# Attention with v stationary, reordered groups, and the second LayerNorm's normalisation moved to ScalarE

### What does this kernel compute?

```python
h = relu(layernorm(x))                                    # x: 64 x 128 tokens x 128
q, k, v = split(h @ W_qkv)                                # 4 heads of 32
scores = einsum('bhid,bhjd->bhij', q, k) / sqrt(32) + where(adj == 0, -inf, 0)
x = x + einsum('bhij,bhjd->bhid', softmax(scores), v)     # heads put side by side
h = relu(layernorm(x))
h = relu(adj @ (h @ Wg0 + bg0))
h = relu(adj @ (h @ Wg1 + bg1))
for p in (1, 2, 3, 4):                                    # LSTM over windows of p tokens
    last = lstm_p(windows(h, p))                          # last hidden state of each window
    h[:, p-1::p] = last
x = x + h
```

### What was edited?

The product of the probabilities and v has v (32 columns) as the stationary operand and the transposed probabilities (128 columns) as the moving one, so that it comes out transposed, a head in each quarter of the partitions. The sums come from a second set of products with a matrix `pick` whose one column of ones puts batch b's sums into row b of the quarter. ScalarE reads both, TensorE transposes them back, and VectorE scales, adds and takes the statistics for two batch elements at a time. ScalarE normalises and clips in one operation for each batch element, with 1/sigma as its scale and -mean/sigma as its bias; the first mix takes adj unscaled. Three small VectorE jobs go to GpSimd: the low part of group 1's hT, the bias sum and the parts of bg. The value product of group 1 goes to another bank and later in the order; the orders of ScalarE and TensorE change as shown. Declarations of tiles and semaphores are left out.

```diff
+        V_BANK = (PRE_V, S0[0] + 3)
...
-            for g in range(GROUPS):
-                g_.memset(v_ext[g][:], 1.0).then_inc(v_ones, 1)
+            g_.memset(pick[:], 0.0).then_inc(pick_zeroed, 1)
+            pool.wait_ge(pick_zeroed, 1)
+            for b in range(GB):
+                g_.memset(pick[:, b * (PART + 1):b * (PART + 1) + 1], 1.0).then_inc(pick_ready, 1)
...
-            def scale_adj(g, half):
-
-                pool.wait_ge(rstd_ready[1], 2 * g + half + 1)
-                for b in pair(half):
-                    l = g_.tensor_scalar(adj_r[g][:, b, :], adjT, rstd[:, 1, g, b:b + 1], 1.0, ALU.mult, ALU.mult)
-                l.then_inc(adj_r_ready[g][half], 1)
-
             for g in range(GROUPS):
                 for half in range(2):
                     rsqrt(0, g, half)
 
-            pool.wait_ge(lstm_w_loaded[0], 16)
-            for p in range(SPLIT):
+            def split_w(p):
                 g_.tensor_scalar(W_hi[:, p], W_lstm[:, 0, p], 1.0, 1.0, ALU.mult, ALU.mult).then_inc(w_hi_ready, 1)
                 pool.wait_ge(w_hi_ready, p + 1)
                 g_.tensor_tensor(W_lo[:, p], W_lstm[:, 0, p], W_hi[:, p].bitcast(F32), ALU.subtract)\
                     .then_inc(w_ready, 1)
+
+            pool.wait_ge(lstm_w_loaded[0], 16)
+            split_w(0)
+            pool.wait_ge(hT_ready, 2)
+            g_.tensor_tensor(hT_lo[1][:], hT[1][:], hT_hi[1][:].bitcast(F32), ALU.subtract).then_inc(hT_lo_ready, 1)
+
+            end = slice(2 * PART, ROWS)
+            pool.wait_ge(bg_loaded, 16 * ROWS // PART)
+            g_.tensor_copy(bg_parts[:], bg_rows[:]).then_inc(bg_hi, 1)
+            pool.wait_ge(bg_hi, 1)
+            g_.tensor_tensor(bg_parts[end], bg_rows[end], bg_parts[end].bitcast(F32), ALU.subtract)\
+                .then_inc(bg_ready, 1)
+            pool.wait_ge(bg_ready, 1)
+            pool.wait_ge(bias_loaded, 16)
+            g_.tensor_tensor(bias[:], lstm_b_sb[:, 0], lstm_b_sb[:, 1], ALU.add).then_inc(bias_summed, 1)
+            pool.wait_ge(bias_summed, 1)
+            g_.tensor_scalar(half_bias[:], bias[:], 0.5, 1.0, ALU.mult, ALU.mult).then_inc(bias_ready, 1)
+            split_w(1)
...
+            def read_oT(g):
+                read(oT[g][:], ps[:, S0[g], :], oT_done, g + 1, oT_ready)
+                read(dT[g][:], ps[:, S0[g] + 1, 0:N], dT_done, g + 1, dT_ready)
 
...
+            def normalize_2(g, half):
+
+                act.wait_ge(shift_2_ready, 2 * g + half + 1)
+                for b in pair(half):
+                    l = a_.activation(hn2[g][:, b, :], X[:, g * GB + b, :], ACT.Relu, bias=shift_2[:, g, b:b + 1],
+                                      scale=rstd[:, 1, g, b:b + 1])
+                l.then_inc(hn2_ready, 1)
+
...
             read_v(0)
-            exp(0, 0)
             read_q(1)
             read_k(1)
-            read_v(1)
+            exp(0, 0)
+            read_probT(0, 0)
             exp(0, 1)
-            read_probT(0, 0)
             read_probT(0, 1)
             exp(1, 0)
+            read_oT(0)
+            read_probT(1, 0)
             exp(1, 1)
-            read_probT(1, 0)
+            read_v(1)
             read_probT(1, 1)
+            normalize_2(0, 0)
+            read_oT(1)
+            normalize_2(0, 1)
 
             for stage in (graph_u1, graph_h1, graph_u2, graph_H):
                 for half in range(2):
                     stage(0, half)
+                if stage is graph_h1:
+                    normalize_2(1, 0)
+                if stage is graph_u2:
+                    normalize_2(1, 1)
...
-            def attend(g, half):
-
-                pe.wait_ge(probT_ready, 2 * g + half + 1)
-                for h in heads_of(half):
-                    for b in range(GB):
-                        c = (b * HEADS + h) * VC
-                        l = mm(ps[:, S0[g] + h, b * PV:(b + 1) * PV], probT[g][:, h, b * N:(b + 1) * N],
-                               v_ext[g][:, c:c + PV], start=True, stop=True)
-                l.then_inc(att_done, 1)
+            def attend(g):
+
+                pe.wait_ge(probT_ready, 2 * g + 2)
+                for b in range(GB):
+                    at = slice(b * N, (b + 1) * N)
+                    for h in range(HEADS):
+                        l = mm(ps[h * HD:(h + 1) * HD, S0[g], at], v_sb[g][:, b * D + h * HD:b * D + (h + 1) * HD],
+                               probT[g][:, h, at], start=True, stop=True)
+                l.then_inc(oT_done, 1)
+                pe.wait_ge(pick_ready, GB)
+                for b in range(GB):
+                    for h in range(HEADS):
+                        l = mm(ps[h * HD:(h + 1) * HD, S0[g] + 1, 0:N], pick[:, b * PART:(b + 1) * PART],
+                               probT[g][:, h, b * N:(b + 1) * N], start=b == 0, stop=b == GB - 1)
+                l.then_inc(dT_done, 1)
+
+            def attend_back(g):
+
+                pe.wait_ge(oT_ready, g + 1)
+                transposed(ps[:, S0[g] + 2, :], batches(oT[g])).then_inc(o_done, 1)
+                pe.wait_ge(dT_ready, g + 1)
+                nc.tensor.transpose(ps[:, S0[g] + 1, P:2 * P], dT[g][:], ident[:]).then_inc(d_done, 1)
 
             def mix_1(g, half):
 
-                pe.wait_ge(hn2_ready, g + 1)
-                pe.wait_ge(adj_r_ready[g][half], 1)
+                pe.wait_ge(hn2_ready, 2 * g + half + 1)
                 for n, b in enumerate(pair(half)):
-                    l = mm(mixed_bank(g, half)[:, n * D:(n + 1) * D], hn2[g][:, b, :], adj_r[g][:, b, :],
+                    l = mm(mixed_bank(g, half)[:, n * D:(n + 1) * D], hn2[g][:, b, :], adjT,
                            start=True, stop=True)
...
             project(1)
+            pe.wait_ge(hT_ready, 2)
+            put_mask(1, 0)
             pe.wait_ge(v_ready, 1)
+            put_mask(1, 3)
+            pe.wait_ge(q_ready, 2)
+            put_mask(1, 1)
+            pe.wait_ge(k_ready, 2)
+            put_mask(1, 2)
+            scores(1)
+            transpose_prob(0, 0)
+            transpose_prob(0, 1)
+            attend(0)
+            transpose_prob(1, 0)
+            attend_back(0)
             value(1)
-            transpose_prob(0, 0)
-            pe.wait_ge(q_ready, 2)
-            put_mask(1, 0)
-            pe.wait_ge(k_ready, 2)
+            transpose_prob(1, 1)
             pe.wait_ge(v_ready, 2)
-            put_mask(1, 1)
-            scores(1)
-            transpose_prob(0, 1)
-            attend(0, 0)
-            transpose_prob(1, 0)
-            attend(0, 1)
-            transpose_prob(1, 1)
-            attend(1, 0)
-            attend(1, 1)
+            attend(1)
+            attend_back(1)
...
-            def normalize_2(g):
-
-                for b in range(GB):
-                    l = v_.tensor_scalar(hn2[g][:, b, :], X[:, g * GB + b, :], mv[:, 1, g, b, 0:1], 0.0,
-                                         ALU.subtract, ALU.max)
-                l.then_inc(hn2_ready, 1)
-
-            def scale_adj(g, half):
-
+            def mean_to_shift(g, half):
+
+                at = slice(pair(half).start, pair(half).stop)
                 dve.wait_ge(rstd_ready[1], 2 * g + half + 1)
-                for b in pair(half):
-                    l = v_.tensor_scalar(adj_r[g][:, b, :], adjT, rstd[:, 1, g, b:b + 1], None, ALU.mult)
-                l.then_inc(adj_r_ready[g][half], 1)
+                v_.scalar_tensor_tensor(shift_2[:, g, at], mv[:, 1, g, at, 0], -1.0, rstd[:, 1, g, at],
+                                        ALU.mult, ALU.mult).then_inc(shift_2_ready, 1)
...
+            def row_sums(g):
+
+                dve.wait_ge(d_done, g + 1)
+                v_.reciprocal(rec[g].rearrange("p b h -> p h b"),
+                              ps[:, S0[g] + 1, P:2 * P].rearrange("p (h r) -> p h r", h=HEADS)[:, :, 0:GB])\
+                    .then_inc(rec_ready, 1)
+                dve.wait_ge(o_done, g + 1)
+                dve.wait_ge(rec_ready, g + 1)
+
             def scale_att(g, half):
 
-                n = 2 * g + half + 1
-                b = S0[g] + half * HALF
-                av = ps[:, b:b + HALF, 0:GB * PV].rearrange("p h (b c) -> p h b c", b=GB)
-                r = half_of(rec[g], half)
-                dve.wait_ge(att_done, n)
-                v_.reciprocal(r, av[:, :, :, HD]).then_inc(rec_ready, 1)
-                dve.wait_ge(rec_ready, n)
-                v_.tensor_tensor(att[g].rearrange("p b h d -> p h b d")[:, half * HALF:(half + 1) * HALF],
-                                 av[:, :, :, 0:HD], r.unsqueeze(3).to_broadcast([P, HALF, GB, HD]), ALU.mult)\
-                    .then_inc(att_ready, 1)
+                at = slice(pair(half).start, pair(half).stop)
+                v_.tensor_tensor(att[g][:, at].rearrange("p b h d -> p (b h) d"),
+                                 part(ps[:, S0[g] + 2, :], half).rearrange("p (c d) -> p c d", d=HD),
+                                 rec[g][:, at].rearrange("p b h -> p (b h)").unsqueeze(2).to_broadcast(
```

(84 more changed lines are left out.)

### What does the profiler show before the change?

How to read it: one execution, slowest core, us unless ns; L and a number is a source line. 1 busy time by engine, 2 the same in 40 slices (tenths; PEclk the granted TensorE clock), 3 DMA queues, 4 the chain that set the end, 5 groups by cost and what they waited for, 6 DMA issues and landing times.

```text
span 85.8 us, 1560 instructions; the slowest of 8 cores (83.9 to 85.8 us)
## 1 busy us (share of the span) xinstructions
PE 75.3 (88%) x570; PEld 65.0 (76%) x570; DVE 56.8 (66%) x171; ACT 52.5 (61%) x135; POOL 21.6 (25%) x43
## 2 busy tenths in 40 slices
PE   2968997959987998999999999999999969999900
PEld 1313556845977998989979989999999959999800
DVE  2009984999499699992285565676566675775670
ACT  2401238249573741566797959776977758877730
POOL 6505199800000028060005050000000398200030
PEclk9999999999999999999999999999999999999995
DMA  0969993000000000000000000000000002200001
GB/s 0 160 222 273 273 243 152 8 0 4 0 0 0 0 8 0 0 0 0 0 4 0 0 0 8 0 0 0 0 0 0 8 0 92 92 0 0 0 25 37
DMA packets 1884, 3.44 MB, mean 40 GB/s; under 512 B 339, under 2 KB 1494, under 8 KB 1750
## 3 DMA queue, kind: packets, MB, share of 16 engines
q1 hardware_dynamic: 1590, 3.03, 13.1%
q10 hardware_dynamic: 288, 0.33, 1.1%
HBM read 2.84 MB, written 0.52 MB: 39 GB/s over the span
## 4 chain that ended last, share of the span: by engine, by line
PE 48%; DVE 25%; ACT 11%; DMA 6%; POOL 5%; issue 2%
PE ps L574 12%; PE ps L641 10%; DMA X<-x_in 6%; PE ps L471 4%; POOL rstd L302 3%; ACT tanh_c L399 3%; DVE stats L731 3%; PE ps L587 3%; DVE prob L786 3%; DVE rmax L784 3%; PE ps L593 3%; PE ps L588 3%; ACT prob L375 2%; PE ps L559 2%; DVE xn L755 2%; PE ps L551 2%
## 5 line engine op out<-in xcount | busy, mean ns | idle before, releaser
L574 PE MATMUL ps<-H,W_lstm 128*128 128x128 f32 (+2 forms) x116 | 18.2, 301 | 0.8 <-DVE H L846 0.8
L574 PEld LDWEIGHTS ps<-H,W_lstm 128*128 128x128 f32 x116 | 15.9, 191 | 1.5 <-DVE H L846 1.0
L641 PE MATMUL ps<-h,W_lstm 128*128 128x128 f32 (+2 forms) x96 | 15.4, 304 | 0.0
L641 PEld LDWEIGHTS ps<-h,W_lstm 128*128 128x128 f32 x96 | 13.5, 191 | 0.3
L399 ACT ACTIVATE tanh_c<-cell 128x256 f32<-128x256 f32 (+2 forms) x22 | 7.9, 357 | 6.9 <-DVE cell L838 4.2
L302 POOL TENSOR_TENSOR rstd<-veps,minus_half 128x2 f32<-128x2 f32 x8 | 5.9, 758 | 23.2 <-DVE veps L744 23.2
L393 ACT ACTIVATE gate_i<-ps,half_bias 128x256 f32<-128x256 f32 (+2 forms) x22 | 8.9, 407 | 2.4 <-PE ps L641 1.3
L393 ACT ACTIVATE gate_o<-ps,half_bias 128x256 f32<-128x256 f32 (+2 forms) x22 | 9.3, 421 | 0.0
L393 ACT ACTIVATE gate_g<-ps,bias 128x256 f32<-128x256 f32 (+2 forms) x22 | 9.0, 409 | 0.0
L653 PE MATMUL ps<-warm_bf 128*128 128x512 bf16 x20 | 6.7, 492 | 2.2 <-DVE ones L859 1.6
L339 POOL TENSOR_SCALAR prob<-H 128x128 f32<-128x128 f32 x7 | 2.3, 324 | 25.4 <-DVE H L846 25.4
(11 more groups left out here) (97 smaller groups left out, 148.2 us busy)
## 6 DMA issues: line engine op xcount, KB each, us to landing
W_lstm<-WihT_in SPq DMA_DIRECT2D x1, 1024.0 KB, 8.0
W_lstm<-WhhT_in SPq DMA_DIRECT2D x1, 768.0 KB, 10.3
out<-prob SPq DMA_DIRECT2D x2, 192.0 KB, 1.9
X<-x_in SPq DMA_DIRECT2D x1, 256.0 KB, 6.2
wqkv<-W_qkv_in ACTq DMA_DIRECT2D x1, 192.0 KB, 6.0
X<-x_in ACTq DMA_DIRECT2D x1, 128.0 KB, 5.7
X<-x_in SPq DMA_DIRECT2D x1, 128.0 KB, 5.5
adj_both<-adj_in SPq DMA_DIRECT2D x1, 128.0 KB, 5.8
```

Source lines behind the costliest of these rows:

```text
L574: l = mm(as_tokens(gate_sums_of(it, gate), it), W_lstm[:, 0, it.p - 1, gate * P:(gate + 1) * P], tokens(it), start=True, stop=it.first)
L641: mm(gate_sums_of(it, gate), W_lstm[:, 1, it.p - 1, gate * P:(gate + 1) * P], before(h2, it), start=False, stop=True).then_inc(gate_sums, 1)
```

### What were the times without the change?

| what | value |
|---|---|
| median of 3 runs (lowest, highest) | 87.8 us (87.14, 88.36) |
| profiled execution: its time, its span on the slowest core | 87.89 us, 85.8 us |
| spans of the 8 cores | 83.9 to 85.8 us, granted clock 0.99 to 1.0 |
| busy: TensorE, VectorE, ScalarE, GpSimd | 75.3, 56.8, 52.5, 21.6 us |
| chain that ended last: TensorE, VectorE, ScalarE, DMA, GpSimd | 48%, 25%, 11%, 6%, 5% |
| exponential (L375), mean of 4 | 1060 ns |
| row maxima of the scores (L784), mean of 4 | 1220 ns |
| power for 1/sigma (L302), mean of 8 | 758 ns |

### Faster or slower?

New time over old: 1.082, so slower.

The changed kernel takes 95.72 us (median of 4 runs, 94.67 to 96.82) against 88.08 us before (median of 4): a ratio of 1.082, 95% interval 1.068 to 1.096. By the medians it is slower by 7.6 us. Ratios and intervals are formed from fast executions alone, medians from all, so the ratio stands a little nearer to 1 than the quotient of the medians.

What follows compares the result with a forecast made beforehand. The prediction took one chain through four engines, from exponential to scaled adj, to bound the kernel up to the mixes, with TensorE hardly idle afterwards. Losses of 1.1 and some 0.8 to 1.3 us, about 1.9 together, gave 89.7 us, range 87.0 to 92.3.

Steps and rivals of the forecast that it cites:

- Slower, because the chain through ScalarE gets longer: Attention of both groups: added ScalarE reads alternate strictly with exponentials, and a transpose back is added; slower given 0.51.
- about 1.1 us before each read of group 0's transposes: ScalarE in group 0's attention: after an exponential of 1.06 us it waits about 1.1 for transposes, then reads for 1.02.
- Narrow products overlap, so that 32 cost 2.0 to 2.3 us: TensorE, attention: 32 narrow products a group, four overlapping, cost 2.0 to 2.3 us in place of 3.71.
- the time would pass 95 us if they did not overlap: TensorE, attention: a case on the slow side, narrow products without overlap, total above 95 us; no chance of its own.
- The sum of 1.9 us: Whole kernel: 1.1 us lost at group 0's mixes plus some 0.8 to 1.3 new at group 1's, about 1.9.
- half a group's work on VectorE, given as 1.75 us: VectorE after the transpose back: a half costs 0.43 + 0.42 + 0.44 + about 0.4, given as 1.75 us.
- The mixes start 1.1 us later than before: TensorE, first mix: mix 2 of group 0 starts near 35.4 against 34.30, behind group 1's transpose back.
- ScalarE holds u2 back for group 1's shift, another 0.8 to 1.3 us: ScalarE, in order, reads u2 after group 1's shift: 36.77 becomes about 39.4, some 0.8 to 1.3 us newly lost.
- 0.4 us between the shift and the read of u2: ScalarE before linear 2 of group 0: group 1's shift at about 39.0, the read of u2 at about 39.4.

### Why was the prediction wrong?

The forecast was 89.7 us, within 87.0 to 92.3; the kernel takes 95.7 against 88.1. The main cause of the slowdown is TensorE's clock. The new attention makes TensorE and ScalarE wait for each other in turns, TensorE is thinly busy (1.21 of 4 us on one core), and the granted clock falls to its lower level, 0.50, for some 3 to 10 us on each core before the mixes, and on five of them once more around linear 2. With 25 filler products, which compute nothing, put into those waits and nothing else changed, the clock stayed at 1.0 through the attention and the graph layers on all eight cores of the profiled execution, and the time fell to 91.3 us: 4.2 of 7.6 us, against the kernel before on the same chip (4.0 us by the two ratios).

The Trainium skill, in its page "TensorE: Matmul & The Clock Gate", Part 1, has the slower rate as the default that activity lifts. The trace agrees: on core 0 the granted clock fell between two steps, with TensorE idle, and was back at 1.00 by 27 us, after TensorE had been busy without a gap since 23.9 us. The page's section on oscillation of the clock gate describes bursts of products shorter than the waits between them, each of which finds the clock down again. Core 0 shows such waits, 2.06 and 1.11 us with 1.09 us of transposes between, but those transposes still ran at full rate, and only the products behind the second wait found the clock down; on core 1 the same two waits brought no fall, and it came some 8 us later.

Step by step:

- *Slower, because the chain through ScalarE gets longer.* Right, and ScalarE's waits were nearly as laid out: the forecast had about 1.1 us before each read of group 0's transposes, and the trace shows 1.67 (TensorE was still at group 1's scores) and 1.18.
- *Narrow products overlap, so that 32 cost 2.0 to 2.3 us.* Right at full clock: 1.08 + 1.08 us, where the wide ones took 3.71. "TensorEngine Tiling (Array Packing)" of the Trainium skill states under Tiling Modes that tiles run independently; these products agree. At the lower clock they took 1.93 + 1.93 us on core 2. The forecast also said that the time would pass 95 us if they did not overlap. It did pass 95, but they overlap: the reason is the clock.
- *The sum of 1.9 us.* This is the step that failed. It has no term for the clock. Its own account has ScalarE read and take an exponential (1.02 + 1.06 us) between two steps of TensorE, thus some 2.1 us in which TensorE stands idle (2.06 measured), and it counted this only as delay of the next step, at durations measured at full clock. The missing term is 4.2 us. The sum also took the lower end of its own 0.8 to 1.3 us for the loss at linear 2, and half a group's work on VectorE, given as 1.75 us, adds up to 1.69; both are small beside it.
- *The mixes start 1.1 us later than before.* With the clock held, about right: the first mixes start 21.2 us behind the start of group 0's scores (12.30 to 33.52), against 19.6 and 20.5 for the two halves on core 0 before (31.92 and 32.79); the second half's, some 0.5 us in, are 1.2 us later.
- *ScalarE holds u2 back for group 1's shift, another 0.8 to 1.3 us.* The mechanism was right and the size short. With the clock held, linear 2 starts 26.8 us behind the scores (12.30 to 39.07) against 23.5 before (12.29 to 35.80), 3.3 us later, and the whole kernel is 3.4 us longer. The forecast left 0.4 us between the shift and the read of u2; the two normalisations that stand there took 0.88 us (482 ns each, overlapping a little), and two more pairs of 0.88 and 0.86 us stand before the mixes. The Trainium skill, in "ScalarE: Activation LUTs" under "What ACT_TABLE_LOAD costs", gives 186 ns + 0.833 ns a column + 93 ns for each operand that is a column of values; for 128 columns and two such operands that would be an estimate of 479 ns, which the trace bears out.
- *The jobs moved to GpSimd.* The forecast had no term for them, which was right on most cores. On the slowest core of the profiled execution GpSimd waited for the LSTM weights before it came to the low part of hT, and TensorE stood idle 1.9 us for it and lost the clock already at 18 us. In the execution profiled with fillers and the changed order together, the slowest core again had this wait (1.69 us) and this fall. What it adds to the median was not measured.

The two parts of the change are not additive: the attention part alone took 92.3 us, the LayerNorm part alone 88.7, each against 87.8, thus 5.3 us if added, and both together cost 7.6. The excess goes with the second fall of the clock, which neither part alone shows on any core. Moving ScalarE's two normalisations of group 1 behind the read of u2 removed that fall on all cores and gave back 2.4 us, but only 0.7 (not clear of the noise) where fillers held the clock. How the 3.4 us that remain at full clock divide between the attention's chain, ScalarE's order and the normalisations was not measured.

### What carries over to other kernels?

When work is taken off TensorE, price what its waits do to the rate of what is left. Follow its busy share stage by stage, and where it gets thin ahead of a critical stage, either keep another group's work between the steps, as the kernel before did, or put cheap products there, which gave back 4.2 us here. Two parts of a change can together bring about a fall of the clock that neither has alone, so they should be timed together as well as apart. An operation moved to an engine that works in order costs its own length, and its wait, in front of everything behind it.

### What did the runs show of the hardware that was not expected?

- The clock falls at different times on different cores: in one execution of the changed kernel the spans ran from 89.3 to 94.8 us with clocks of 0.976 to 0.921, from the same program on equal amounts of data. Not all of that spread is the clock: core 7 (94.5 us, clock 0.953) began group 0's scores at 16.0 us, the other seven at 11.7 to 13.1. Why the same waits bring the clock down on core 0 and not on core 1 is open.
- The lower level is paid for behind the idle stretch, in the work that follows: core 0 idled from 19.6 us on, its transposes at 21.7 us still ran at full clock, the clock fell between 23 and 24 us, in the second wait, and the lower level covered the products of 24 to 26 us, when TensorE was fully busy. A read of idle time alone would put the loss in the wrong place.
- bf16 filler products of 128x512, put into banks that were free at the moment, held the clock on all cores of the profiled execution and did not delay the work between them: the second transposes of group 0 start 9.2 us behind its first scores with them (12.30 to 21.48) and without (12.50 to 21.68).
